# Query and key parts in six writes and two reads per tile, other steps for projection and norm, tokens loaded by batch

## What was changed

- The parts of a tile go to a common DRAM buffer in six writes, already in stacked order (a high or middle part is written more than once); one read per lane and chunk brings a stack back. Before it was one write and one read for each pairing and lane: twelve in the stages with heads of 8, six in the grouped stage.
- In the two stages with heads of 8, turning of y, output projection and norm of the last batch stand at later steps, and the rotary stage's query and value projections of the next batch at other steps.
- Only the first place of the stacks is cleared before the first projections, by VectorE; the second place after them. GpSimd's other clears follow its splits.
- The first stage loads x in eight transfers, one for each batch, and norms with two sets of buffers, unrolled. Routers of the expert stages are loaded there once.

```diff
 def stage_load(core, ahead):
...
-            sp.dma_start(core.x[:, :, :], x_tokens).then_inc(loaded, 16)
+            for b in range(B):
+                sp.dma_start(core.x[:, b * TB:(b + 1) * TB, :], d["x"][b].rearrange("(j p) c -> p j c", p=P)).then_inc(loaded[b], 16)
+                if b == 0:
+                    for dst, name in consts:
+                        sp.dma_start(dst[:, :], d[name]).then_inc(const_loaded, 16)
...
-            dve.wait_ge(loaded, 16)
-            with dve.Fori(0, B) as b:
+            def apply(b):
+                dve.wait_ge(rstd_ready, b + 1)
+                if b >= 2:
+                    dve.wait_ge(turned, b - 1)
+                norm_apply(nc, core, b, places[b % 2]).then_inc(xn_ready, 1)
+
+            for b in range(B):
+                dve.wait_ge(loaded[b], 16)
                 chain.at(b * NORM_STEPS)
-                norm_stats(nc, dve, core, chain, b).then_inc(var_ready, 1)
-                dve.wait_ge(rstd_ready, b + 1)
-
-                dve.wait_ge(turned, b + 1)
-                norm_apply(nc, core, b).then_inc(xn_ready, 1)
+                norm_stats(nc, dve, core, chain, b, places[b % 2]).then_inc(var_ready, 1)
+                if b > 0:
+                    apply(b - 1)
+            apply(B - 1)
...
+        self.norm_at = (1, 2) if gate else (3, 0)
...
             else:
-                slots[0][3] += turns
-                slots[0][4].append(("project", 0, 0))
-                slots[1][3].append(("norm", 0, 0))
+                slots[1][1] += turns
+                slots[2][0].append(("project", 0, 0))
+                slots[3][1].append(("norm", 0, 0))
...
             elif self.rope:
-                places = [(0, 0), (0, 1), (0, n_steps - 1), (1, 0), (1, 1)]
+                places = [(0, 0), (0, 1), (0, 3), (1, 0), (1, 3)]
...
                     rows = KW if what == "k" else P
-                    sp.dma_start(w["scratch"][place, t, :, 0:rows].rearrange("s p t -> p s t"), parts[0:rows, t])\
-                      .then_inc(parts_written[t], 16)
+                    out = stack_rows[place, t, 0:rows * len(Q_PARTS)].rearrange("(h s d) t -> s h d t", s=len(Q_PARTS), d=D)
+                    for number, part in enumerate(K_PARTS if what == "k" else Q_PARTS):
+                        sp.dma_start(out[number], parts[0:rows, t, part]).then_inc(parts_written[t], 16)
...
-                    for stack_rows, c, part, lane in copies(what):
-                        src = w["scratch"][place, t, part, 0:rows].rearrange("(h e d) t -> e d h t", e=cfg.lanes, d=D)[lane]
-                        sp.dma_start(stacks[stack_rows, place, c, at * heads:(at + 1) * heads], src)\
-                          .then_inc(stacks_ready[place], 16)
+                    back = stack_rows[place, t, 0:rows * len(Q_PARTS)].rearrange("(h e m) t -> e m h t", e=cfg.lanes, m=len(Q_PARTS) * D)
+                    for lane in range(cfg.lanes):
+                        for c, numbers in enumerate(cfg.chunk_parts):
+                            first, size = lane * cfg.lane, len(numbers) * D
+                            sp.dma_start(stacks[first:first + size, place, c, at * heads:(at + 1) * heads],
+                                         back[lane][numbers[0] * D:numbers[0] * D + size]).then_inc(stacks_ready[place], 16)
...
-            nc.gpsimd.memset(q[:, :, CH - 1], 0.0).then_inc(stacks_cleared, 1)
-            for tile, value in clears[WEIGHTS_CLEARED:]:
-                nc.gpsimd.memset(tile, value).then_inc(cleared, 1)
...
-                        if epilogue and (g, o) == (1, 2):
+                        if epilogue and (g, o) == cfg.norm_at:
                             apply_norm(b - 1)
...
-            nc.vector.memset(k[:, :, CH - 1], 0.0).then_inc(stacks_cleared, 1)
+            for tile in (k, q):
+                nc.vector.memset(tile[:, 0, CH - 1], 0.0).then_inc(stacks_cleared, 1)
...
+            dve.wait_ge(parts_ready, TILES)
+            for tile in (k, q):
+                nc.vector.memset(tile[:, 1, CH - 1], 0.0).then_inc(stacks_cleared, 1)
...
-        router = sb("router", [P, E])
+        router = core.routers[ROUTER]
```

More of the change, by code:

```diff
@@ L49, in __init__ @@
         self.minus_half = self.sbuf(ctx, "minus_half", [P, TB])
+        self.routers = {n: self.sbuf(ctx, f"router_{n}", [P, dram[n + "_router"].shape[1]]) for n in "fh"}
         self.stats = self.sbuf(ctx, "stats", [P, TB, 6])
@@ L103, in settle, with __init__, norm_stats @@
         engine.wait_ge(self.sem, self.base + self.n)
-def norm_stats(nc, dve, core, chain, b):
+class NormPlace:
+    def __init__(self, core, ctx, name):
+        self.stats = core.sbuf(ctx, name + "_stats", [P, TB, 6])
+        self.mean_var = core.sbuf(ctx, name + "_mean_var", [P, TB, 2])
+        self.var_eps = core.sbuf(ctx, name + "_var_eps", [P, TB])
+        self.rstd = core.sbuf(ctx, name + "_rstd", [P, TB])
+        self.xn = core.sbuf(ctx, name + "_xn", [P, TB, C])
+def norm_stats(nc, dve, core, chain, b, place=None):
+    place = place or core
     nc.vector.memset(core.pause[:, :], 0.0)
     for j in range(TB):
-        last = nc.vector.bn_stats(core.stats[:, j, :], core.x[:, ds(b * TB + j, 1), :].rearrange("p a c -> p (a c)"))
+        last = nc.vector.bn_stats(place.stats[:, j, :], core.x[:, ds(b * TB + j, 1), :].rearrange("p a c -> p (a c)"))
     chain.inc(last)
@@ L118, in norm_stats, with norm_rstd, norm_apply, norm_turn @@
     for j in range(TB):
-        last = nc.vector.bn_aggr(core.mean_var[:, j, :], core.stats[:, j, :])
+        last = nc.vector.bn_aggr(place.mean_var[:, j, :], place.stats[:, j, :])
     chain.inc(last)
     chain.settle(dve)
[L122 to L130, removed]
+    return nc.vector.tensor_scalar(place.var_eps[:, :], place.mean_var[:, :, 1], EPS, None, ALU.add)
+def norm_rstd(nc, core, place=None):
+    place = place or core
+    return nc.gpsimd.tensor_tensor(place.rstd[:, :], place.var_eps[:, :], core.minus_half[:, :], ALU.pow)
+def norm_apply(nc, core, b, place=None):
+    place = place or core
     for j in range(TB):
-        last = nc.vector.tensor_scalar(core.xn[:, j, :], core.x[:, ds(b * TB + j, 1), :].rearrange("p a c -> p (a c)"),
-                                       core.mean_var[:, j, 0:1], core.rstd[:, j:j + 1], ALU.subtract, ALU.mult)
-    return last
-def norm_turn(nc, core, out):
+        last = nc.vector.tensor_scalar(place.xn[:, j, :], core.x[:, ds(b * TB + j, 1), :].rearrange("p a c -> p (a c)"),
+                                       place.mean_var[:, j, 0:1], place.rstd[:, j:j + 1], ALU.subtract, ALU.mult)
+    return last
+def norm_turn(nc, core, out, place=None):
+    place = place or core
     for j in range(TB):
-        last = nc.tensor.transpose(out[:, j * P:(j + 1) * P], core.xn[:, j, :], core.ident[:, :])
+        last = nc.tensor.transpose(out[:, j * P:(j + 1) * P], place.xn[:, j, :], core.ident[:, :])
     return last
@@ L148, in stage_load @@
     nc, d = core.nc, core.dram
-    loaded, const_loaded, ahead_loaded = core.sem("x_loaded"), core.sem("const_loaded"), core.sem("ahead_loaded")
-    made = core.sem("constants_made")
+    const_loaded, made, ahead_loaded = core.sem("const_loaded"), core.sem("constants_made"), core.sem("ahead_loaded")
+    loaded = [core.sem(f"x_loaded_{b}") for b in range(B)]
     chain = Count(core.sem("load_chain"))
@@ L153, in stage_load @@
     turned, taken = core.sem("turned"), core.sem("taken")
-    x_tokens = d["x"].rearrange("b (j p) c -> p (b j) c", p=P)
+    consts = [(core.ident, "ident"), (core.ident16, "ident16"), (core.mask_ij, "mask_ij"), (core.mask_ji, "mask_ji")]
+    consts += [(core.routers[n], n + "_router") for n in "fh"]
     with ExitStack() as ctx:
         bank = core.psum(ctx, "turn_bank", [P, 2, T])
+        places = [NormPlace(core, ctx, f"norm_{u}") for u in range(2)]
         block = ctx.enter_context(nc.Block())
@@ L173, in _ @@
             pool.wait_ge(made, 2)
-            with pool.Fori(0, B) as b:
+            for b in range(B):
                 pool.wait_ge(var_ready, b + 1)
-                norm_rstd(nc, core).then_inc(rstd_ready, 1)
+                norm_rstd(nc, core, places[b % 2]).then_inc(rstd_ready, 1)
         @block.vector
         def _(dve):
-            dve.wait_ge(loaded, 16)
-            with dve.Fori(0, B) as b:
+            def apply(b):
[3 more added lines that the diff above has]
+                norm_apply(nc, core, b, places[b % 2]).then_inc(xn_ready, 1)
@@ L189, in _ @@
+            apply(B - 1)
         @block.tensor
         def _(pe):
[L192 to L199, removed]
+            pe.wait_ge(const_loaded, 16 * len(consts))
+            for b in range(B):
+                pe.wait_ge(xn_ready, b + 1)
+                if b >= 2:
+                    pe.wait_ge(taken, b - 1)
+                norm_turn(nc, core, bank[:, b % 2, :], places[b % 2]).then_inc(turned, 1)
@@ L201, in _ @@
         @block.scalar
         def _(act):
[L203 to L208, removed]
+            for b in range(B):
```

(53 more changed lines are left out.)

## The program it belongs to

```python
x = x + attn_rope(_layernorm(x))      # 16 heads of 8, causal, rotary, biases
x = x + ffn_linear(_layernorm(x))     # 8 experts, top 2
x = x + attn_decay(_layernorm(x))     # 16 complex heads of 64
x = x + ffn_linear(_layernorm(x))
x = x + attn_gqa(_layernorm(x))       # 8 heads of 32, 2 key heads, gated
x = x + ffn_gated(_layernorm(x))      # 9 experts, top 2
x = x + attn_bilinear(_layernorm(x))  # 16 heads of 8
x = x + ffn_gated(_layernorm(x))

# the core of the attention layers
q, k, v = proj(wq, bq), proj(wk, bk), proj(wv, bv)
att = softmax(mask(einsum('bhqd,bhkd->bhqk', q, k) / sqrt(d)))
y = einsum('bhqk,bhkd->bhqd', att, v)
return einsum('btc,oc->bto', y, wp) + bp
```

## Baseline

| what | before |
|---|---|
| time, median of 3 (lowest, highest) | 4118.87 us (4110.35, 4133.62) |
| the profiled execution's own time | 4106.42 us |
| span of that execution | 4104.5 us |
| PE busy | 3368.1 us (82%) |
| DVE busy | 2959.0 us (72%) |
| ACT busy | 2488.5 us (61%) |
| POOL busy | 1895.6 us (46%) |
| mean granted TensorE clock | 0.934 |
| DMA, mean over the span | 42 GB/s |

### Its profile

How to read it: one execution, slowest core, us unless ns; L and a number is a source line. 1 busy time by engine, 2 the same in 40 slices (tenths; PEclk the granted TensorE clock), 3 DMA queues, 4 the chain that set the end, 5 groups by cost and what they waited for, 6 DMA issues and landing times. The chain is left out here.

```text
span 4104.5 us, 70481 instructions
## 1 busy us (share of the span) xinstructions
PE 3368.1 (82%) x22255; PEld 2076.0 (51%) x22298; DVE 2959.0 (72%) x5482; ACT 2488.5 (61%) x4874; POOL 1895.6 (46%) x1783
## 2 busy tenths in 40 slices
PE   2888875899999999999999668999959648778596
PEld 1444464566666666666666653433347512222374
DVE  3777746899898989999999565667643458888433
ACT  1444434799999999999999432333324426666343
POOL 3222114677777777776766243333217531010175
PEclk9999987999999999999999788999969869999698
DMA  2222111011111111111111211212111222221113
GB/s 60 50 51 43 36 55 36 21 28 26 24 25 25 24 26 24 27 23 24 25 24 23 63 36 44 63 47 55 34 59 53 77 52 49 41 55 29 56 52 98
DMA packets 142768, 170.77 MB, mean 42 GB/s; under 512 B 21254, under 2 KB 104392, under 8 KB 142412
## 3 DMA queue, kind: packets, MB, share of 16 engines
q1 hardware_dynamic: 130908, 143.30, 14.5%
q0 software_dynamic: 9216, 18.89, 1.6%
q10 hardware_dynamic: 2304, 4.20, 0.3%
HBM read 86.89 MB, written 36.18 MB: 30 GB/s over the span
## 5 line engine op out<-in xcount | busy, mean ns | idle before, releaser
L831 ACT ACTIVATE probs<-score_bank 128x1024 f32<-128x1024 f32 (+1 forms) x576 | 563.6, 978 | 732.6 <-PE score_bank L697 730.4
L1015 DVE TENSOR_REDUCE maxima<-max_bank 128x2 f32<-128x1024 f32 (+2 forms) x576 | 668.2, 1163 | 323.3 <-PE max_bank L657 322.6
L2354 POOL TENSOR_TENSOR g<-knorm,e_tab 128x512 f32<-128x512 f32 (+3 forms) x512 | 447.7, 907 | 368.7 <-ACT knorm L2192 356.8
L712 PE MATMUL out_bank<-probs,v 128*32 128x256 f32 (+2 forms) x4352 | 416.4, 398 | 0.9 <-ACT probs L831 0.5
L1892 PE MATMUL proj_bank<-xT,pack 128*128 128x512 f32 x768 | 387.1, 613 | 21.4 <-issue 11.4
L697 PE MATMUL score_bank<-q,k 64*128 64x512 bf16 (+2 forms) x1504 | 297.7, 361 | 92.2 <-ACT probs L831 58.5
L657 PE MATMUL max_bank<-k,q 62*128 62x512 bf16 (+3 forms) x1525 | 309.1, 366 | 50.1 <-DMA q<-v_scratch 30.2
L1938 PE MATMUL y_bank<-v,pT 128*128 128x128 f32 x2560 | 319.6, 282 | 29.2 <-ACT scaled L2223 29.2
L1938 PEld LDWEIGHTS y_bank<-v,pT 128*128 128x128 f32 x2560 | 308.2, 198 | 31.8 <-issue 31.8
L1912 PE MATMUL s_bank<-k,q 128*128 128x512 f32 (+3 forms) x1024 | 299.2, 435 | 5.7 <-POOL q L2336 4.2
L2207 ACT ACTIVATE u<-u,neg_max 128x512 f32<-128x512 f32 (+3 forms) x512 | 281.5, 551 | 1.5
(11 more groups left out here) (298 smaller groups left out, 8118.3 us busy)
## 6 DMA issues: line engine op xcount, KB each, us to landing
swapped<-crossed SPq DMA_DIRECT2D x256, 128.0 KB, 2.3
q<-g_scratch SPq DMA_DIRECT2D x96, 128.0 KB, 3.0
xcur<-xT SPq DMA_DIRECT2D x37, 256.0 KB, 2.3
y_all<-expert_rows SPq DMA_DIRECT2D x32, 256.0 KB, 5.8
a_scratch<-parts SPq DMA_DIRECT2D x16, 384.0 KB, 2.4
k<-a_scratch SPq DMA_DIRECT2D x96, 64.0 KB
q<-a_scratch SPq DMA_DIRECT2D x96, 64.0 KB
g_scratch<-parts SPq DMA_DIRECT2D x16, 384.0 KB, 2.5
```

The source lines that it names most:

```text
L712: last = nc.tensor.matmul(out_bank[ST * r:ST * (r + 1), g % OP, low:high], v[:, place, j, cfg.khead(g * HG + r), :], probs[:, where, r % 2 ...
L831: nc.scalar.activation(probs[:, (g * NS + o) % SLOTS, :, 0:width], score_bank[:, o % SP_, :, 0:width], ACT.Exp, scale=cfg.scale).then_inc( ...
L1015: nc.vector.tensor_reduce(out, found, AX_X, ALU.max).then_inc(max_free, 1)
L2354: last = nc.gpsimd.tensor_tensor(part(g[:, m % 2], i), knorm[:, 0:WIDTH[i]], part(e_tab[:, parity(m)], i), ALU.mult)
```

## A guess before measuring

Stages follow one another, so time lost at a stage's start is lost from the end; 15 + 15 + 17 + 12 + 10 = 69 us off 4119 gives 4050 us, range 4012 to 4085.

## On the chip

New time over old: 1.0092, so slower.

| | before | after |
|---|---|---|
| time, median of 6 runs (lowest, highest) | 4118.34 us (4110.18, 4133.62) | 4155.35 us (4151.62, 4172.27) |
| ratio to before, 95% interval | | 1.0092 (1.0065 to 1.0119) |
| the profiled execution's own time, its span | 4106.42, 4104.5 us | 4172.27, 4170.5 us |
| mean granted TensorE clock in it | 0.934 | 0.916 |
| written to HBM in it | 36.18 MB | 56.62 MB |

The change made the kernel slower, by about 37 us.

The account below looks back on a forecast made before the run.

Parts of the forecast that it names:

- the grouped stage goes from 7 transfers to 8 per tile: Grouped attention stage: a tile takes 8 transfers in place of 7, for which nothing was counted.
- the doubled bytes: Stack transfers through DRAM: the bytes written double; no separate time was put on it.
- strongest way to a slower end: Moved items collide with maxima on the spare bank; 14 bodies lose 6 us each, 84 us, ending at about 4134 us.
- The first stage: Load and norm: x landing by batch starts the norm some 8 us earlier, round trips are filled; 15 us off.
- the rotary and bilinear starts: PE's waits for the query stack, 25.44 and 30.2 us: somewhat over half of each goes, 15 and 17 us.
- The bodies of the rotary and bilinear stages: Norm's transposes wait 16.7 us for the shared spare bank; the norm moves ahead of that item, 10 us off.
- The loading of routers: Four expert stages: routers already lie in SBUF, so 12 of PE's 15.5 us of waits go.

## Afterwards

### Why the prediction was wrong

The kernel was forecast to fall by 69 us, to 4050 us, and rose by 37 us, to 4155 us. One stage was priced wrongly. With that stage's transfers put back the kernel took 4057.3 us, 62 less than before; that this is near the 69 of the sum is in part luck, since its terms missed in both directions.

**The step that failed.** The forecast said that the grouped stage goes from 7 transfers to 8 per tile, and counted nothing for it. It counted transfers and did not ask how each is laid out. The new line writes every part in the order heads, parts, rows. The rotary and bilinear stages have 16 heads in a tile. The grouped stage has two in its key tile and four in a query tile, and its writes kept 0.13 and 0.27 of the 16 DMA engines busy, which is two and about four, at 44 and 91 GB/s. The writes of a tile took 10.7 to 12.9 us in place of 2.5 to 2.8 us, three tiles in a row, the next batch's stacks landed after they were needed, and TensorE waited: a body grew from 65.7 to 77 us and the stage from 580 to 679 us. That is the main cause of the measured outcome. With the grouped stage alone put back on its old transfers the kernel took 4057.3 us, 98 us less than the changed kernel. With the same six writes and the same bytes, but rows in partition order, it took 4063.0 us; with rows by heads again and nothing else altered, 4173.7 us.

The forecast did name the doubled bytes, and in the grouped stage they cost little: the 4063.0 us were reached with all 56.62 MB written, against 36.18 MB before. Its strongest way to a slower end, moved steps that collide on the spare bank, did not come about: the bodies of both stages with moved steps became shorter.

**The starts.** The first stage was to give 15 us and gave 17.2. At the rotary and bilinear starts somewhat over half of TensorE's wait for the query stack was to go, 15 and 17 us. The waits fell by about that, from 25.4 to 13.2 us and from 30.2 to 13.3, but the starts themselves, from the stage's first transfer to the first reload of `xcur` (the next batch's input), gave 7.5 us (55.4 to 47.9) and 12.5 us (54.9 to 42.4). A part of each wait was only exchanged: the change put GpSimd's clears of `v` behind its splits, and TensorE now waits 7.2 and 6.6 us for them before it comes to wait for the stack, against nothing and 2.1 us before. At the rotary start the parts were ready 2.8 us earlier, the six writes of the key took 3.2 us longer than the one (5.6 and 2.5), and the stretch of the reads, with the query's write in it, fell from 23.8 to 15.9 us.

The split of transfers over engines lies behind the faster reads too, in the good direction. An old read filled 8 partitions; while the old reads of the rotary start ran, 0.45 to 0.54 of the DMA engines were busy, about 8 of 16, and each read ended with 8 packets of 4 bytes, where a new read of 48 partitions ends with 16 (the slow grouped writes end with 2 and 4, as many as they have heads). Windows of the kernel before, at the rotary key's reads (with the query's write behind them) and at the query's reads alone (stretch and its length in us; busy time of PE, PEld, DVE, ACT and POOL; clock, share of the 16 DMA engines, GB/s):

```profile
66.90:79.20 12.30, 0.00 (x0) 0.00 (x0) 0.00 (x0) 0.10 (x1) 10.42 (x9) 1.00 0.54 96
79.30:90.60 11.30, 0.00 (x0) 0.00 (x0) 0.00 (x0) 0.00 (x0) 0.00 (x0) 1.00 0.45 70
```

The same in the kernel after, with reads of 48 partitions: the key's reads with the query's writes behind them, then the query's reads alone:

```profile
51.00:58.90 7.90, 1.52 (x4) 1.00 (x4) 0.99 (x1) 0.27 (x1) 5.95 (x6) 1.00 0.93 199
60.00:64.00 4.00, 0.00 (x0) 0.00 (x0) 0.00 (x0) 0.00 (x0) 2.95 (x3) 1.00 1.06 181
```

The share adds up the packets' times, which overlap here, so it can pass 1. The share of 0.54 and 0.45 beside 8 partitions stood in the trace of before, and with it the question that was not asked of the new writes. What the wider reads gave by themselves is argued from these rows and was not tested alone.

**The bodies and the routers.** The bodies of the rotary and bilinear stages were to give 10 us, from the norm's transposes that waited 16.7 us for the spare bank. From the first reload of xcur on, the rotary stage shrank by 15.7 us (455.3 to 439.6) and the bilinear one by 12.3 us (484.1 to 471.8), 28 together. The 16.7 us are gone, and the waits of the projections for the updated query tile fell from 16.1 to 8.7 us. Which of the moved items did it was not tried. Against this stands a loss that the forecast did not have: in the rotary bodies the scores now wait 22.4 us for the next batch's query stack, 2.7 us before. Its six writes take longer than the one, and its projections stand at other steps; which of the two it was, was not tried. The loading of routers was to give 12 us: TensorE's wait there fell from 15.5 to 8.6 us, so by 6.9, since a wait for its own sequencer took part of the place. In the profiles this is hidden, as the linear stages became longer by 10 us each at a lower clock, which is told below.

### What to carry to other kernels

Price a transfer by the slowest dimension of its DRAM side too, before its bytes or its count: here the SBUF side had 64 or 128 partitions, and with 2 or 4 heads outermost in DRAM only 2 or 4 of the 16 engines did the work. A helper that serves several shapes has to be priced for each of them: here the stage with 2 and 4 heads lost 99 us, while the two with 16 heads became 23 and 25 us shorter. The share of busy DMA engines in a window where transfers of one kind run shows it at once: 0.13 and 0.27 for the slow writes, 0.54 for those with 16 heads. And price a start by when its last transfer lands, not by the wait for it: that wait fell by 12.3 us at the rotary start, and the start by 7.5.

### What the runs showed of the hardware that was not expected

The linear stages do the same work in all profiles (VectorE is busy for 80.3 us in each) at two speeds, 120 to 124 us and 129 to 134 us. Windows of both linear stages in the kernel before:

```profile
555.90:678.80 122.90, 90.27 (x672) 88.03 (x672) 80.34 (x275) 43.55 (x145) 39.25 (x33) 0.85 0.18 52
...
2308.90:2432.60 123.70, 90.93 (x672) 88.68 (x672) 80.32 (x275) 43.55 (x145) 39.24 (x33) 0.84 0.20 61
```

And in the kernel after:

```profile
515.50:647.90 132.40, 102.79 (x672) 100.38 (x672) 80.32 (x275) 43.42 (x145) 39.16 (x33) 0.74 0.14 49
...
2292.50:2426.40 133.90, 102.98 (x672) 100.56 (x672) 80.33 (x275) 43.40 (x145) 39.25 (x34) 0.74 0.19 56
```

The mean granted clock, as a share of the higher level of 2.4 GHz (the lower, 1.2 GHz, is 0.5), is 0.85 and 0.84 before and 0.74 after, and TensorE's busy time is 90 and 91 us before and 103 us after. In either kernel TensorE idles 3.02 us ahead of each norm's transposes in this loop, so the idle time alone does not set it. With the grouped stage back on its old transfers the first linear stage took 120.2 us at 0.85 and the second 134.1 us at 0.74, so one program shows both. In all four profiles of changed kernels the second took 134 us. Whether the routers' earlier loading has a part in that, or only the moment at which the loop begins, stays open; it was not tried. The decay stage, which the change does not touch, took 1630 us in the profile of before and 1634 to 1645 us in those of the changed kernels, at a mean clock of 0.97 in each; that too is left open.
